# Four code blocks moved between square roots, and a two-element copy written as a maximum

**Profiler page.** How to read it: one execution, slowest core, us unless ns; L and a number is a source line. 1 busy time by engine, 2 the same in 40 slices (tenths; PEclk the granted TensorE clock), 3 DMA queues, 4 the chain that set the end, 5 groups by cost and what they waited for, 6 DMA issues and landing times.

```text
span 845.6 us, 19922 instructions
## 1 busy us (share of the span) xinstructions
PE 633.0 (75%) x7375; PEld 277.8 (33%) x7375; DVE 775.4 (92%) x1724; ACT 665.8 (79%) x774; POOL 456.5 (54%) x266
## 2 busy tenths in 40 slices
PE   1586669776868718787876877788777877999688
PEld 0222223544533303233322323333333333444243
DVE  7979999898864999999999999999999999999863
ACT  3899984423399919898998989899898996999811
POOL 3000016010369957999999899899988980000000
PEclk9976668656779968999999899999988898999979
DMA  6344452003150502240504224050522405740001
GB/s 226 103 149 158 147 167 99 3 2 125 76 205 7 207 0 108 102 200 9 208 16 192 115 95 200 8 208 2 206 101 107 205 3 215 271 199 8 26 1 50
DMA packets 20059, 95.80 MB, mean 113 GB/s; under 512 B 7573, under 2 KB 12705, under 8 KB 15882
## 3 DMA queue, kind: packets, MB, share of 16 engines
q1 hardware_dynamic: 19978, 94.59, 29.0%
HBM read 90.13 MB, written 2.88 MB: 110 GB/s over the span
## 4 chain that ended last, share of the span: by engine, by line
DVE 58%; ACT 14%; PE 13%; issue 9%; DMA 2%; DVEq 1%; SPq 1%; POOL 1%; ACTq 0%; POOLq 0%
DVE idx L670 14%; DVE val L665 13%; DVE left L667 11%; ACT hot L1093 7%; DVE xnT L848 6%; PE psG L1423 5%; DVE gagg L855 4%; ACT junk L1132 4%; PE psG L1466 4%; DVE gst L845 3%; DMA pts_dram<-hot 1%; DVE st L615 1%; SPq L348 1%; POOL hot L565 1%; PE psK L1195 1%
## 5 line engine op out<-in xcount | busy, mean ns | idle before, releaser
L1423 PE MATMUL psG<-hot,fcur 128*32 128x512 bf16 x6144 | 387.7, 406 | 119.0 <-ACT hot L1093 104.3
L565 POOL TENSOR_SCALAR hot<-spread,stepb 128x2048 uint8<-128x2048 f16 x216 | 422.9, 1985 | 45.8 <-PE psG L1423 30.6
L1093 ACT ACTIVATE hot<-spread,stepb 128x2048 uint8<-128x2048 f16 x200 | 388.5, 1999 | 0.0
L1423 PEld LDWEIGHTS psG<-hot,fcur 128*32 128x32 bf16 x6144 | 163.8, 101 | 341.3 <-ACT hot L1093 116.3
L670 DVE FIND_INDEX8 idx<-val,key 128x8 uint32<-128x512 f32 x256 | 170.3, 680 | 0.0
L665 DVE MAX8 val<-left 128x8 f32<-128x512 f32 x192 | 122.2, 676 | 0.0
L848 DVE TENSOR_REDUCE xnT<-psG 128x512 f32 (+1 forms) x128 | 86.2, 674 | 20.6 <-ACT junk L1132 20.6
L667 DVE MATCH_REPLACE8 left<-val,left 128x512 f32<-128x512 f32 x128 | 85.3, 672 | 0.0
L1195 PE MATMUL psK<-pts 4*128 4x512 f32 x128 | 70.5, 674 | 18.2 <-DMA pts<-pts_dram 18.2
L835 DVE TENSOR_SCALAR hot<-spread,pos 128x2048 bf16<-128x2048 f16 x96 | 66.2, 746 | 0.1
L526 POOL COPY spread<-wkv 128x512 f32<-128x512 f32 x1 | 0.6, 611 | 113.3 <-DMA hot<-in_L_attn_Wo 113.3
(11 more groups left out here) (256 smaller groups left out, 620.9 us busy)
## 6 DMA issues: line engine op xcount, KB each, us to landing
spread<-idx_dram SPq DMA_DIRECT2D x16, 4096.0 KB, 11.8
spread<-in_ctx SPq DMA_DIRECT2D x16, 1024.0 KB, 4.8
fcur<-feat SPq DMA_DIRECT2D x16, 96.0 KB, 12.8
x<-in_x SPq DMA_DIRECT2D x1, 1024.0 KB, 5.4
hot<-in_L_attn_Wo SPq DMA_DIRECT2D x1, 1024.0 KB
hot<-in_L_attn_mask SPq DMA_DIRECT2D x1, 1024.0 KB, 5.5
hot<-in_L_attn_weight SPq DMA_DIRECT2D x1, 1024.0 KB, 7.7
key<-max_dram SPq DMA_DIRECT2D x16, 64.0 KB, 2.0
```

Source lines behind the costliest of these rows:

```text
L565: pool.tensor_scalar(low_bytes(i % 2, m), spread[:, slot, RG * D * i:RG * D * (i + 1)], SAT, stepb[:, m:m + 1], ALU.mult, ALU.add).then_in ...
L1093: act.activation(low_bytes(i % 2, m), spread[:, slot, RG * D * i:RG * D * (i + 1)], ACT.Identity, bias=stepb[:, m:m + 1], scale=SAT).then_ ...
L1423: mm = pe.matmul(psG[F * j:F * j + F, i % 4, :], fcur[:, slot, part, m, :], hot[:, i % 2, m, D * j:D * j + D], start=(part == 0 and m == O ...
```

**Old kernel.**

| quantity | value |
|---|---|
| median of 3 executions | 856.55 us |
| the three | 843.73, 856.55, 892.54 us |
| profiled execution, its time | 847.56 us |
| profiled execution, its span | 845.6 us |
| VectorE busy | 775.4 us (92%) |
| ScalarE busy | 665.8 us (79%) |
| TensorE matmuls busy | 633.0 us (75%) |
| GpSimd busy | 456.5 us (54%) |
| chain that ended last, by engine | DVE 58%, ACT 14%, PE 13%, issue 9% |
| of the chain, the statistics copy (L855) | 4% |

**Reference program.**

```python
def _L1_xattn_ref(xyz, feat, W, b, gamma, beta):
    idx = bknn(xyz[:, 0:2, :], K)                  # 32 nearest of 512 points
    g = jnp.take_along_axis(feat, idx_flat[:, None, :], axis=2)
    ...
    x = jnp.einsum('bnkf,gf->bnkg', g, W) + b
    mean = jnp.mean(x, axis=(0, 2), keepdims=True)
    var = jnp.var(x, axis=(0, 2), keepdims=True)
    xn = (x - mean) * jax.lax.rsqrt(var + BN_EPS)
    x = jax.nn.relu(gamma[None, :, None] * xn + beta[None, :, None])
    return jnp.max(x.reshape(B, F, N, K), axis=-1)
...
x = x + _L1_xattn_ref(ctx_4096, _layernorm(x, axis=-1), ...)
```

**Change tried.** The copy of the aggregated statistics becomes a reduction with a maximum over an axis of length one. The first four blocks that ScalarE makes (batch 0, groups 0 and 1) leave the loop and stand one ahead of each square root of the fourth layer norm. TensorE gets a wait for the features of batch 0.

```diff
-                dve.tensor_copy(gagg[:, bass.ds(b, 1), :].rearrange("p a s -> p (a s)"), gcur[:, slot, :]).then_inc(gagg_up, 1)
+                dve.tensor_reduce(gagg[:, bass.ds(b, 1), :].rearrange("p a s -> p (a s)"), gcur[:, slot, :].unsqueeze(2), AX.X, ALU.max).then_inc(gagg_up, 1)
...
+            def step_block(b, slot, i, last, m):
+                act.wait_ge(g_mm, freed(b, i, m))
+                act.activation(low_bytes(i % 2, m), spread[:, slot, RG * D * i:RG * D * (i + 1)], ACT.Identity,
+                               bias=stepb[:, m:m + 1], scale=SAT).then_inc(steps_up, 1)
+
             def steps(b, slot, i, last):
                 for m in chunks_of("act", last, i):
...
+                    step_block(b, slot, i, last, m)
...
-            root(3)
+            act.wait_ge(masks_up, 1)
+            act.wait_ge(idx_ld, 16)
+            first_blocks = [(i, m) for i in range(2) for m in chunks_of("act", False, i)]
+            for t in range(NT):
+                i, m = first_blocks[t]
+                act.wait_ge(preset_up, i + 1)
+                step_block(0, 0, i, False, m)
+                root(3, (t,))
             act.preload_act_table(ACT.Square)
...
-                        steps(g + slot, slot, i, last)
+                        if slot or i >= 2 or not first_ones:
+                            steps(g + slot, slot, i, last)
...
+            pe.wait_ge(idx_ld, 32)
             for slot in range(2):
                 middle(LAG + slot, slot, False, slot == 0)
```

More of the change, by code:

```diff
@@ L1088, in _ @@
             copy_turned(2, (NT - 2,))
+            def step_block(b, slot, i, last, m):
+                act.wait_ge(g_mm, freed(b, i, m))
+                act.activation(low_bytes(i % 2, m), spread[:, slot, RG * D * i:RG * D * (i + 1)], ACT.Identity,
+                               bias=stepb[:, m:m + 1], scale=SAT).then_inc(steps_up, 1)
             def steps(b, slot, i, last):
                 for m in chunks_of("act", last, i):
-                    act.wait_ge(g_mm, freed(b, i, m))
-                    act.activation(low_bytes(i % 2, m), spread[:, slot, RG * D * i:RG * D * (i + 1)], ACT.Identity,
-                                   bias=stepb[:, m:m + 1], scale=SAT).then_inc(steps_up, 1)
+                    step_block(b, slot, i, last, m)
             root(2, (NT - 1,))
```

**Estimate beforehand.** VectorE paces the steady part, but GpSimd's 30.6 us of waiting for PE was taken as the ceiling of the gain. From 847.6 us profiled, less 27 to 28 and less 0 to 2, it predicted 819 us, range 811 to 829.

**After the run.** The edit saved 4.0% of the run time.

The changed kernel took 810.31 us (median of four executions, 809.01 to 811.40) against 850.59 us before (median of four, 843.73 to 892.54). The ratio is 0.9598, with a 95% interval of 0.9572 to 0.9625, about 4% faster, if only the executions within 1.5% of the fastest of their kernel are compared. The two medians alone would give 0.953, because executions of the kernel before scatter upwards by up to 49 us; the changed kernel's lie within 2.4 us of each other, which is part of the result.

The account below looks back on a forecast made before the run.

Parts of the forecast that it names:

- The copy is held by GpSimd, the maximum is free: Copy of one batch's mean and variance: GpSimd holds it, sixteen taking 37.8 us together; as a maximum each costs about 0.2 us.
- VectorE gives back more than GpSimd can use, and GpSimd's work is the ceiling: VectorE alone would return about 35 us; GpSimd's 30.6 us idle for PE caps the gain, put at 27 to 28.
- two or three for new waits among three engines with nearly equal work: Two or three microseconds of GpSimd's 30.6 us ceiling should stay as new waits between three engines.
- The four early blocks give 0 to 2 us: ScalarE's four early blocks, 2.0 us each, save 0 to 2 us, as GpSimd's blocks already limit this stretch.
- the blocks fit between the square roots: ScalarE's four early blocks fit between the roots, the last ending at 232.46, its reciprocal starting at 233.47; the cast may slip 0.3 us.
- The sum, 819 us with a range of 811 to 829: Whole kernel: 847.6 us of the profiled execution, less 27 to 28 and less 0 to 2, is about 819 us.
- The scatter of the kernel before comes from the copy: Times before (843.7 to 892.5) scatter as if the held copy lasted differently each time; the median may fall more than the profile.

**Why the prediction was nearly right: the mechanism held, the recovered time was set too low.**

The cause of the measured outcome: in the kernel before, VectorE's copy of two statistics per partition is held by GpSimd's code blocks, and the same two numbers written as a maximum over an axis of one element are not. With the copy alone put back into the changed kernel the time was 850.23 us; with the maximum alone put into the kernel before it was 810.71 us, the changed kernel's 810.31 within scatter.

- **The copy is held by GpSimd, the maximum is free: right.** It was read from a copy of 21.83 us that ended with GpSimd's run of 34 blocks, and from reductions of 0.67 us beside it. The maximum takes 0.155 us in each of the sixteen batches (0.2 had been predicted). In a bare kernel with GpSimd's blocks back to back, a copy of two elements took 1.94 us, the maximum 0.15, a copy of one element 0.15 and a copy out of PSUM 0.16, so it isn't the copy as such: with two one-element copies in place of the maximum the kernel took 810.90 us. The Trainium skill (SBUF — State Buffer, Who interferes with whom) divides copy and reduction in the same way; its account, that the one that comes second is blocked until the other finishes, fits the 1.94 us, but not the copies of 21.8 us, which passed over eleven block ends.
- **VectorE gives back more than GpSimd can use, and GpSimd's work is the ceiling: right, and reached in full.** The prediction took GpSimd's 30.6 us of waiting for PE as the most there was to win, and kept back two or three for new waits among three engines with nearly equal work. That subtraction is the step that failed. GpSimd made its 216 blocks in one run of 421.90 us with no wait at all, where first block to last end had been 453.87: 32.0 us against the 27 to 28 forecast. That is the 30.6 us of waits, 13.95 of them in one piece behind the copy of batch 0 and 16.7 in fourteen waits of up to 2.25 us, and 1.4 us by which the blocks in pieces took longer in all than in one run (423.2 against 421.9). Between 382 and 455.5 us of the changed kernel, VectorE (72.11 of 73.50 us busy) and ScalarE (71.25) had just enough to spare to keep out of its way.
- **The four early blocks give 0 to 2 us: right, at the lower end.** With them and without them the kernel takes 810.31 and 810.71 us. From GpSimd's first block to batch 0's statistics it is 44.7 us in the changed kernel (237.69 to 282.38) and 44.7 in the one before (240.90 to 285.63): GpSimd's blocks set that stretch, and ScalarE's lead shortens it by nothing. That the blocks fit between the square roots held but for the first, behind which a table load of 1.28 us came that had not been counted. From GpSimd's memset to its first block it was 22.13 us; the kernels without the early blocks took 21.80 to 22.42.
- **The sum, 819 us with a range of 811 to 829: 9 us too high.** The 810.31 us lie 0.7 under the range. The profiled executions fell by 37.3 us where about 28.5 had been summed. Of the difference, 4.5 us are GpSimd's stretch, as above, less the 1 us that the early blocks did not give. 3.2 us are chance: they came in ahead of GpSimd's first block, where the same code starts the memset anywhere from 214.45 to 219.10 us. 2.1 us came in the last stretch, which takes 148.7 to 149.4 us in the three traces without a held copy and 150.6 to 152.2 us in the five with one; by what path the copy costs them, no run isolates.
- **The scatter of the kernel before comes from the copy: in keeping with the times, but not shown.** Three kernels without the held copy gave twelve executions between 808.96 and 813.75 us; every kernel with it scattered from 840 upwards, to 892.54. One traced execution of 855.44 us shows what an upward step can be made of: a second copy, in the steady part, held for 13.73 us, with 13.95 us of idle GpSimd behind it.

Why a copy sometimes passes over many block ends is open. It did so for batch 0 in all five traces (20.95 to 21.83 us) and once in batch 8. Asking for batch 0's copy 0.6 us after the start of a block instead of 1.7 left it at 20.95 us. Fixed addresses for the copies of batches 1 and 2 (0.36 and 1.95 us), more blocks allowed ahead, operations queued behind the copy and ScalarE's blocks beside it did not make a long one: in bare kernels 24 copies at 24 points of the block, and six with GpSimd allowed eleven blocks ahead, all passed within 1.98 us.

**What to carry to other kernels.**

Where VectorE and GpSimd work at the same time, look in the rows for a tiny VectorE operation whose mean is far above its size (here two elements in 2365 ns) and whose end coincides with GpSimd's: write it as a reduction, in pieces of one element, or out of PSUM. Weigh such a hold by the engine that has the least room after it is gone, here GpSimd's 30.6 us of waiting; where the other engines' busy time stays under that engine's, the whole of it can come back, as it did here. An early start for one engine is worth nothing while another one's blocks set that stretch: compare from the first block of the engine that paces to the first result.

**What the runs showed of the hardware that was not expected.**

- Copies of two elements were held for 21.8 us, over eleven block ends, in the same kernel in which others waited for one; the long ones end only when GpSimd's run of blocks does. The copy stalls VectorE, VectorE ScalarE (18.96 us, with the copy put back), ScalarE PE (19.15), and the stop of PE ends GpSimd's run, which lets the copy through; GpSimd then stands for 13.95 us.
- The stop costs TensorE something after it too: with the copy put back, the first 48 matmuls behind 19.15 us of idle PE took 4.68 us, the 48 ahead of it 2.77, and the granted clock was 0.58 for those 4.6 us and 1.00 ahead.
- In a bare kernel of GpSimd's blocks and small copies, the hold runs to the end of the block to within some hundredths of a microsecond: from 1.94 us down to 0.17 us as the copy is asked for later, and 1.98 us as soon as it comes after the next block's start.
